# First-layer attention on one Trainium2 core: split queries and keys laid out by six transfers of 24 rows

## The diff under test

The channels come out of the MLP in the order "place in a head first, then head" (`w2c`, a copy of `w2` with its columns turned over by GpSimd, and `b2` read in that order). So a part has, for each of the 8 places, its 16 heads on neighbouring rows of DRAM, 32 KB in all, which is what one row of `qsp` or `ksp` holds. Keys are stored as five parts (0, 1, 2, 0, 1), so that the three rows of parts that face part i of the queries are neighbours too. Each sequence takes six transfers of 24 rows in place of 36 of eight rows, and three stores in place of four; they no longer go by halves of the tokens. The second layer's search aims at 55 in place of 56, and its count of the missing places is rounded by two more operations of GpSimd for each pair of tiles, with a few operations at the end that notice ties.

```diff
@@ -232,8 +232,7 @@
                 link(nc.vector.reduce_sum(il[:], frow[:], AX_X))
                 link(nc.vector.tensor_scalar(slide[:], fcol[:], il[:, 0:1], -BIG, ALU.is_gt, ALU.mult))
 
-                link(nc.vector.tensor_scalar(ranks1[:], fcol[:, 0:24], 2.0, float(2 + 2 * (DH1 - IL)),
-                                             ALU.mult, ALU.add))
+                link(nc.vector.tensor_scalar(ranks1[:], fcol[:, 0:24], float(1 + DH1 - IL), None, ALU.add))
                 link(nc.vector.tensor_copy(identb[:], ident[:]))
                 link(nc.vector.tensor_scalar(hide[:], slide[:, DH1 - 2 * IL:DH1 + IL], -3.38e38, None, ALU.max))
                 dve.wait_ge(w_in, WEIGHTS_IN)
@@ -308,7 +307,7 @@
                     mm.then_inc(y_ready, 1)
 
 
-        qk_parts = nc.dram_tensor("qk_parts", [2, SPLITS, P, N], BF16, kind="Internal").ap()
+        qk_parts = nc.dram_tensor("qk_parts", [2, 2 * SPLITS - 1, P, N], BF16, kind="Internal").ap()
 
         def at_least(eng, s, value):
 
@@ -341,6 +340,7 @@
                     xnT0 = sb("xnT0", [P, N], ctx=ctx)
                     w1 = [sb(f"{m}_w1", [P, HID], ctx=ctx) for m in "qkv"]
                     w2 = [sb(f"{m}_w2", [P, HT, D], ctx=ctx) for m in "qkv"]
+                    w2c = [sb(f"{m}_w2_by_channel", [P, HT, D], ctx=ctx) for m in "qk"]
                     b1 = sb("b1", [P, 3, HT], ctx=ctx)
                     b2 = sb("b2", [P, 2], ctx=ctx)
                     b2v = sb("b2v", [P, D], ctx=ctx)
@@ -350,8 +350,8 @@
                     ps_h = ps("ps_h", [P, HT, 512], ctx)
                     ps_o = ps("ps_o", [P, 2, 512], ctx)
                     (q_in, k_in, v_in, ones_set, hid_ready, gelu_done, out_ready, out_read, parts_stored, spread_in,
-                     step) = fresh(ctx, "q_in", "k_in", "v_in", "ones_set", "hid_ready", "gelu_done", "out_ready", "out_read",
-                                   "parts_stored", "spread_in", "mlp_step")
+                     step, turned_over) = fresh(ctx, "q_in", "k_in", "v_in", "ones_set", "hid_ready", "gelu_done", "out_ready", "out_read",
+                                   "parts_stored", "spread_in", "mlp_step", "w2_by_channel")
                     there = (q_in, k_in, v_in)
                     LOADS = (5, 4, 4)
                     STEPS = [(m, c) for m in range(3) for c in range(N // 512)]
@@ -370,28 +370,36 @@
                                                  ).then_inc(there[m], 16)
                                     if m < 2:
                                         sp.dma_start(b2[:, m:m + 1], A[f"L0_attn_{name}_b2"]
-                                                     .rearrange("(p o) -> p o", o=1)).then_inc(there[m], 16)
+                                                     .rearrange("(h d) -> d h", d=DH0)).then_inc(there[m], 16)
                                 sp.dma_start(b2v[:], A["L0_attn_v_b2"].partition_broadcast(P)).then_inc(v_in, 16)
                             sp.wait_ge(ones_set, 2)
                             for m, dst in enumerate((qsp, ksp)):
-                                for c in range(2):
-                                    sp.wait_ge(out_read, 2 * m + c + 1)
-                                    half = slice(c * 512, (c + 1) * 512)
-                                    sp.dma_start(qk_parts[m].rearrange("j p n -> p j n")[:, :, half], parts[:, m, :, half]
-                                                 ).then_inc(parts_stored, 16)
-                                    sp.wait_ge(parts_stored, 16 * (2 * m + c + 1))
-                                    for i in range(SPLITS):
-                                        for j in range(SPLITS):
-                                            r = (SPLITS * i + j) * DH0
-                                            src = qk_parts[m, (i, j)[m], :, half].rearrange("(h d) n -> d h n", d=DH0)
-                                            sp.dma_start(dst[r:r + DH0, :, half], src).then_inc(spread_in, 16)
-                            sp.wait_ge(spread_in, 16 * 4 * SPLITS * SPLITS)
+                                sp.wait_ge(out_read, 2 * (m + 1))
+                                sp.dma_start(qk_parts[m, 0:SPLITS].rearrange("j p n -> p j n"), parts[:, m]
+                                             ).then_inc(parts_stored, 16)
+                                if m == 1:
+                                    sp.dma_start(qk_parts[m, SPLITS:2 * SPLITS - 1].rearrange("j p n -> p j n"),
+                                                 parts[:, m, 0:SPLITS - 1]).then_inc(parts_stored, 16)
+                                sp.wait_ge(parts_stored, 16 * (2 * m + 1))
+                                rows = qk_parts[m].rearrange("j (d h) n -> (j d) (h n)", h=H)
+                                for i in range(SPLITS):
+                                    r, at = SPLITS * i * DH0, i * DH0 * m
+                                    sp.dma_start(dst[r:r + SPLITS * DH0].rearrange("p h n -> p (h n)"),
+                                                 rows[at:at + SPLITS * DH0]).then_inc(spread_in, 16)
+                            sp.wait_ge(spread_in, 16 * 2 * SPLITS)
 
                         @block.gpsimd
                         def _(pool):
                             nc.gpsimd.memset(va[:, :, :, DH0:DH0 + 1], 1.0).then_inc(ones_set, 1)
                             pool.wait_ge(ones_set, 1)
                             nc.gpsimd.memset(ksp[KR - DH0:KR + 2], 1.0).then_inc(ones_set, 1)
+                            pool.wait_ge(ones_set, 2)
+                            for m in range(2):
+                                pool.wait_ge(there[m], 16 * LOADS[m])
+                                for i in range(HT):
+                                    nc.gpsimd.tensor_copy(w2c[m][:, i, :].rearrange("p (d h) -> p h d", h=H),
+                                                          w2[m][:, i, :].rearrange("p (h d) -> p h d", d=DH0)
+                                                          ).then_inc(turned_over, 1)
 
                         @block.tensor
                         def _(pe):
@@ -411,11 +419,13 @@
                                     pe.wait_ge(gelu_done, HT * s)
                                     if s >= 3:
                                         pe.wait_ge(out_read, s - 2)
+                                    if m < 2 and c == 0:
+                                        pe.wait_ge(turned_over, HT * (m + 1))
                                     o = ps_o[:, (s - 1) % 2, :]
                                     h = hid[:, (s - 1) % 2]
                                     if m < 2:
                                         for i in range(HT):
-                                            mm = nc.tensor.matmul(o, w2[m][:, i, :], h[:, i, :],
+                                            mm = nc.tensor.matmul(o, w2c[m][:, i, :], h[:, i, :],
                                                                   start=(i == 0), stop=(i == HT - 1))
                                     else:
                                         for t in range(4):
@@ -1151,7 +1161,7 @@
             GROUPS = N // GR
             AHEAD = 3
             SOUGHT = range(12, PR)
-            TARGET = 56.0
+            TARGET = 55.0
             SEGS = 8
             PICK1 = 24
             SHORTER, LONGER = 0.6, 1.3
@@ -1407,8 +1417,11 @@
                             if p not in SOUGHT:
                                 return
                             pool.wait_ge(seen4, sought(p) + 2)
-                            nc.gpsimd.tensor_scalar(left[:, p, :], last[:, p, :], float(2 * TOPK - wide(p)), None,
-                                                    ALU.add).then_inc(left_ready, 1)
+                            link(nc.gpsimd.tensor_scalar(last[:, p, :], last[:, p, :], 2 * TOPK - wide(p) - 0.5, 0.5,
+                                                         ALU.add, ALU.mult))
+                            link(nc.gpsimd.tensor_scalar(left[:, p, :], last[:, p, :], ROUND, None, ALU.add))
+                            nc.gpsimd.tensor_scalar(left[:, p, :], left[:, p, :], ROUND, None, ALU.subtract
+                                                    ).then_inc(left_ready, 1)
 
                         nc.gpsimd.memset(ex[:], 0.0).then_inc(ex_zero, 1)
                         for i in range(-3, PR):
@@ -1777,6 +1790,14 @@
                                                    ranks1[:].unsqueeze(1).to_broadcast([P, many, PICK1]), ALU.is_equal))
                         do(nc.vector.tensor_tensor(lowest[:, first:PR, :], lowest[:, first:PR, :], kept[:, first:PR, :],
                                                    ALU.is_gt))
+                        do(nc.vector.tensor_tensor(last[:, first:PR, :], last[:, first:PR, :], left[:, first:PR, :],
+                                                   ALU.is_gt))
+                        done()
+                        do(nc.vector.scalar_tensor_tensor(last[:, first:PR, :], kept[:, first:PR, :], 0.0,
```

(4 more changed lines are left out.)

## The computation

```python
def _mlp(x, w1, b1, w2, b2):
    h = gelu(x @ w1 + b1)            # 128 -> 512
    return h @ w2 + b2               # 512 -> 128
q = split_heads(_mlp(x, q_w1, q_b1, q_w2, q_b2))    # [2, 16, 1024, 8]
k = split_heads(_mlp(x, k_w1, k_b1, k_w2, k_b2))
v = split_heads(_mlp(x, v_w1, v_b1, v_w2, v_b2))
attn = softmax(einsum('bhqd,bhkd->bhqk', q, k) * 8 ** -0.5)
out = einsum('bhqk,bhkd->bhqd', attn, v)            # then a projection, a gated FFN, a residual
...
# second layer: 16 heads of 64, mixed scores, only the 64 highest of each row are kept
vk = top_k(dots, 64)[0][..., -1:]
dots = where(dots < vk, mask_value, dots)
attn = softmax(dots)
```

## Baseline

| what | value |
|---|---|
| median of three runs | 3117.32 us |
| the profiled execution's own time, and its span | 3120.7 us, 3119.0 us |
| PE, DVE, ACT, POOL busy | 71%, 65%, 54%, 27% |
| DMA: mean rate over the span | 68 GB/s |
| 84 to 111 us: PE busy, granted clock, DMA share | 27.0 of 27 us, 1.00, 0.52 |
| 111 to 169 us: PE busy, granted clock, DMA share | 0.37 of 58 us, 0.54, 0.52 |
| 169 to 500 us: PE busy, granted clock, DMA share | 289.0 of 331 us, 0.86, 0.05 |

### One profiled run, no edit

The page is one execution under the profiler, slowest core; times in us unless marked ns, Lnnn a source line. Parts: engine busy times, 40 slices in busy tenths (PEclk is TensorE's granted clock), DMA queues, the critical chain, the costliest instruction groups (busy, mean ns, idle before and its releaser), DMA issues. The chain is left out here.

```text
span 3119.0 us, 54933 instructions
## 1 busy us (share of the span) xinstructions
PE 2218.3 (71%) x15932; PEld 1176.2 (38%) x15932; DVE 2021.3 (65%) x7925; ACT 1686.6 (54%) x3681; POOL 850.5 (27%) x3207
## 2 busy tenths in 40 slices
PE   2479968957777776766572998696666677777765
PEld 1223332234444444445340333412433444444454
DVE  4167723459888987878322774242888878878781
ACT  2147741225777877777220676222367768777761
POOL 2000000004655554534010000000056555544430
PEclk7779977955788888887785998687578879888878
DMA  2400011122333433431233000202223333434302
GB/s 71 71 11 0 0 29 27 61 62 71 93 95 107 112 112 104 123 97 32 92 71 47 1 1 2 55 7 71 69 69 103 101 92 110 117 111 120 96 4 99
DMA packets 192647, 211.85 MB, mean 68 GB/s; under 512 B 75992, under 2 KB 168296, under 8 KB 191848
## 3 DMA queue, kind: packets, MB, share of 16 engines
q1 hardware_dynamic: 192360, 208.52, 25.2%
HBM read 112.40 MB, written 95.94 MB: 67 GB/s over the span
## 5 line engine op out<-in xcount | busy, mean ns | idle before, releaser
L1473 PE MATMUL pc<-mix,ex 128*128 128x128 f32 (+2 forms) x2560 | 513.1, 344 | 452.0 <-ACT aT L1584 230.8
L1473 PEld LDWEIGHTS pc<-mix,ex 128*128 128x128 f32 (+2 forms) x2560 | 379.7, 219 | 691.9 <-DVE mix L1749 252.0
L626 DVE TENSOR_REDUCE mx<-sm 128x1 f32<-128x1024 f32 x256 | 306.9, 1219 | 188.5 <-PE sm L517 178.4
L1453 PE MATMUL pb<-dots,kron_pre 128*128 128x116 f32 (+40 forms) x784 | 376.4, 602 | 53.9 <-DMA dots<-dots_dram 52.1
L604 ACT ACTIVATE pt<-st 128x512 f32<-128x512 f32 x512 | 296.7, 602 | 171.3 <-PE st L532 164.9
L1547 ACT ACTIVATE junk<-xs,bound 128x212 bf16<-128x212 f32 (+44 forms) x416 | 336.4, 809 | 25.8 <-POOL bound L1351 25.6
L1584 ACT COPY aT<-pc 68x128 f32<-68x128 f32 (+4 forms) x704 | 233.0, 337 | 150.6 <-PE pc L1473 148.3
L517 PE MATMUL sm<-ksp,qsp 72*128 (+1 forms) x512 | 168.3, 414 | 122.4 <-DVEq L620 116.9
L1709 DVE MAX8 seg<-wk 128x8 f32<-128x26 f32 (+61 forms) x1664 | 243.4, 223 | 0.0
L1559 ACT ACTIVATE below<-xs,bound 128x212 bf16<-128x212 f32 (+25 forms) x208 | 168.3, 809 | 126.9 <-POOL bound L1351 100.5
L1529 ACT COPY dstage<-pa 128x72 f32<-128x72 f32 (+24 forms) x200 | 144.5, 725 | 164.2 <-PE pa L1434 161.9
(11 more groups left out here) (277 smaller groups left out, 3597.7 us busy)
## 6 DMA issues: line engine op xcount, KB each, us to landing
qT_dram<-qT SPq DMA_DIRECT2D x2, 4096.0 KB
qg<-qT_dram SPq DMA_DIRECT2D x64, 128.0 KB, 6.1
at_dram<-ostage SPq DMA_DIRECT2D x32, 256.0 KB, 6.6
mixed_out<-at_dram SPq DMA_DIRECT2D x16, 512.0 KB, 10.6
qsp<-qk_parts SPq DMA_DIRECT2D x36, 128.0 KB
ksp<-qk_parts SPq DMA_DIRECT2D x36, 128.0 KB
dots_dram<-dstage SPq DMA_DIRECT2D x16, 249.0 KB
dots_dram<-dstage SPq DMA_DIRECT2D x16, 241.0 KB
```

Of the source, the lines that this page charges most:

```text
L626: ins = nc.vector.reduce_max(mx[:, side, qt:qt + 1], sm[:, qt % 2, :], AX_X)
L1453: mm = nc.tensor.matmul(pb[:, n % 2, 0:c1 - c0], kron_pre[:].rearrange("p h i -> p (h i)"), dots[:, t % 3, c0:c1], start=True, stop=not end)
L1473: mm = nc.tensor.matmul(pc[0:rows, b, m * P:(m + 1) * P], ex[:, p % 2, j, first_of[kb]:first_of[kb] + rows], mix[:, j, :], start=True, sto ...
```

## Expected

The prediction took the transfers laying out queries and keys to bound the stretch before the first score, twice in the run. 3117 us less 76 (38 a sequence) plus 3 for waits gave 3044 us, between 3015 and 3072.

## Timing with the edit

Run time went down by 2.5%.

The changed kernel takes 3032.77 us, the median of four runs (3027.72 to 3035.57); the kernel before took 3110.29 us in the four runs beside them (3101.97 to 3119.54). The ratio is 0.9752, 95% interval 0.9713 to 0.9791, a gain of 77.5 us. The forecast was 3044 us, between 3015 and 3072.

What follows compares the result with a forecast made beforehand.

Steps and rivals of the forecast that it cites:

- That the transfers set the end of this stretch: Before the first layer's first score: 36 layout transfers a sequence, not compute, set when scores start, after TensorE idles 57.6 us.
- That more rows at once raise the rate: Layout of queries and keys: six transfers of 24 rows would run faster than 36 of eight rows at 57 GB/s.
- Three times the rate, 170 GB/s: Layout of queries and keys: three times the rows filled gives 170 GB/s, so three transfers take 14 us.
- The five-part store: Keys' store before their layout: five parts, 1.3 MB, 5 us at full rate, ready at 104.5 us, landing near 114.
- The waits for the turned weights: First-layer MLP: TensorE waits for GpSimd's copies of the weights, costing 1 to 2 us a sequence.
- The second layer's two added GpSimd operations: Second layer's search: two operations of about 0.3 us per pair of tiles hide ahead of a 3.9 us idle spell.
- The halves of the tokens that no longer overlap the MLP: First-layer layout: no longer sending token halves during the MLP costs 7 us a sequence, counted only in the slower case.
- the counter-case: Whole kernel: wide rows gain nothing, while larger store, lost overlap and new waits add time, 3145 us; slower given 0.04.

## Review

### Why the prediction was right, and which of its terms were off

The main cause of the 77.5 us by which the kernel became faster: the transfers that lay out queries and keys set the start of the first layer's attention, and filling 24 rows at a time in place of 8 doubles their rate. From the start of the MLP's block to the first score it was 107.6 and 110.3 us before and 73.6 and 73.7 us after, 70.6 us less in all. With the transfers cut back to 8 neighbouring rows and nothing else changed it was 117.0 us and the kernel took 3120.0 us, slower than before the change (ratio 1.0095, 1.0052 to 1.0138). Its transfers start 8 us later in the block than before the change, and its store of the keys is larger, which probably makes up what it is slower by.

- **That the transfers set the end of this stretch** was right. TensorE's idle spell in front of the first score went from 57.6 to 22.7 us.
- **That more rows at once raise the rate** was right, and runs of 32 KB in place of 1 KB were not what did it: 24 rows with runs of 1 KB gave 142 GB/s, with 32 KB 151 GB/s; 8 neighbouring rows with 32 KB gave 66. Two things make up the factor. With 8 rows that lie three apart, at the same DMA share, the rate was 115 GB/s, so neighbouring rows share a limit (of SBUF by what speaks for it so far; the rows of DRAM lay apart too). And the DMA share went from 0.48 with 8 rows to 0.77 with 24: in the traces of these stretches nearly always 8 packets are under way at once in the one, and 12 in the other.
- **"Three times the rate, 170 GB/s"** is the step whose size was off. It took the rate as proportional to the rows, from 57 GB/s. But that was a mean over a stretch that also held stores and waits for them. The keys' layout ran at 151 GB/s in its steady part, against 69 to 77 GB/s in two such stretches of before, a factor of about 2. The start was too low and the factor too high, and that the two partly cancelled, so that 170 GB/s lies only 13% above 151, was luck. From the issue of the keys' last transfers to the first score the prediction had 17 us (114 to 131); it took 19.9 us (115.95 to 135.83), and 19.6 us in the second sequence. The two stretches of before (stretch, its length, busy us of five engines, clock, DMA share, GB/s):

```profile
140.00:160.00 20.00, 0.00 (x0) 0.00 (x0) 0.00 (x0) 0.00 (x0) 0.00 (x0) 0.50 0.52 69
...
153.00:165.00 12.00, 0.00 (x0) 0.00 (x0) 0.00 (x0) 0.00 (x0) 0.00 (x0) 0.50 0.58 77
```

- **The five-part store**: predicted to land 9.5 us after the keys are ready (104.5 to 114). From its issue to the next issue that waits for it there were 9.8 us (106.17 to 115.95). That is about as forecast. The queries' store of 768 KB, with nothing ahead of it, took 3.5 us (92.50 to 95.97), so by its rate 1.3 MB would take about 6 us, an estimate; the rest is time behind the queries' layout.
- **The waits for the turned weights**, predicted at 1 to 2 us a sequence, cost nothing. GpSimd's four copies of the queries' weights end at 77.6 us, and TensorE, busy with the first matmuls of the MLP from 68.57 us until it uses them at 78.32 us, never idles for them. In the second sequence it uses them 16.3 us after the block's start, before the change and after it (the lines below: 1597.67 less 1581.39, and 1566.32 less 1550.04). In the first it is 16.1 us against 15.2 us, but that is the clock: the 16 matmuls ahead took 9.9 us in place of 8.8, at a granted clock of 0.71 in place of 0.80. At the clock of before, TensorE would have been ready first (its first load of these weights came 14.8 us after the block's start, the copies end 15.4 us after it), so the margin is about half a microsecond the other way, an estimate from these rows.

```profile
1597.67 3.60 PE L418 MATMUL ps_o<-hid,q_w 128*128 128x512 f32 x8
...
1566.32 3.60 PE L428 MATMUL ps_o<-hid,q_w_by_channel 128*128 128x512 f32 x8
```

- **The second layer's two added GpSimd operations** were to hide. Nothing speaks against it: with the second layer's part alone the ratio to before was 0.9993 (0.9953 to 1.0032), which would not show a cost under 10 us, and the second layer of the first sequence took 949.8 us before and 950.4 us after.
- **The halves of the tokens that no longer overlap the MLP** were in the counter-case at 7 us a sequence. Put back, with 24 rows each, they brought the first score 2.6 and 1.9 us earlier than the same 12 transfers issued late, and the whole time did not move (3034.1 and 3031.6 us).

In sum 73 us was forecast (76 less 3) and 70.6 us came in the stretches it spoke of. The layout of the keys was 2.9 and 2.6 us slower than priced, and the waits for the weights, priced at 3 us in all, cost nothing. The whole gained 77.5 us, 6.9 us more than these stretches. No run ties that part to a cause; it is small beside what whole times differ by without any change. The kernel before had medians of 3096.4 to 3110.3 us in three sets of runs, and between the two profiles the first sequence's attention, same instructions, took 10.4 us longer after the change (clock 0.88 for 0.93), the second's 7.0 us less (0.95 for 0.91). Of the 11 us between the forecast 3044 us and the measured 3032.8 us, 7 us are such a difference too: the forecast started from 3117.3 us for the kernel before, which had 3110.3 us beside the changed one.

The limit of neighbouring rows agrees with the Trainium skill, SBUF — State Buffer, "Door 1: The DMA port swizzle", by which four neighbouring rows share a port and a transfer gets at most 27.2 GB/s for each port that its rows reach. An estimate from that page's figure is 54 GB/s for 8 rows and 163 GB/s for 24. The traces show 66 (and 69 to 77 before the change) and 151, so 24 rows come near the ports' rate, and 8 rows go above it, where the measurement decides; here nine such transfers for different rows stood in the queue at once, and an overlap between them, which no run isolated, could give that. The Trainium skill, DMA: Bandwidth & Descriptors, "Why a DMA increments its semaphore by 16 and not by 1", has a transfer use the largest number of engines up to 16 that divides its number of rows: 8 for 8 rows, 12 for 24. The shares of 0.48 and 0.77 and the 8 and 12 packets under way at once agree, with runs of 32 KB. With runs of 1 KB the share reads higher for the same rows (0.52 to 0.58 with 8 before the change, 0.86 with 24), so there it does not count engines.

### What to carry to other kernels

When a stretch waits for transfers at a DMA share near one half, count the rows of SBUF that each fills and look where they lie: transfers to eight neighbouring rows were slow here with runs of 1 KB and of 32 KB, and the order of channels can be chosen, here at no cost on TensorE, so that one transfer fills many. Do not scale a rate with the rows; here three times the rows gave twice the rate. And take the old rate from a stretch in which nothing but these transfers runs, not from a mean that holds stores and waits. Judge such a change by the stretch between two landmarks, since the whole time of a kernel can move by a similar amount with the granted clock.

### What the runs showed of the hardware

- Eight neighbouring rows were filled at 66 GB/s and eight rows three apart at 115 GB/s, at DMA shares of 0.48 and 0.47: the share counts the time of a packet however slow it is (a median of 3.9 us for 32 KB in the one, 2.1 us in the other), so it alone does not tell how near to its best rate an engine works.
- Runs of 1 KB cost little with 24 rows: 142 GB/s against 151 GB/s at runs of 32 KB.
- A store behind queued transfers is waited for long: 3.5 us for 768 KB with nothing ahead, 9.8 us for 1.3 MB behind the queries' layout.
